# A two-layer graph network on one core: four strided table copies, eight gather tiles per row of edges, and the early sums merged later

**Profiler page.** The page is one execution under the profiler, slowest core; times in us unless marked ns, Lnnn a source line. Parts: engine busy times, 40 slices in busy tenths (PEclk is TensorE's granted clock), DMA queues, the critical chain, the costliest instruction groups (busy, mean ns, idle before and its releaser), DMA issues.

```text
span 3032.8 us, 30735 instructions
## 1 busy us (share of the span) xinstructions
PE 2531.8 (83%) x10731; PEld 1939.2 (64%) x10731; DVE 1719.1 (57%) x3062; ACT 552.5 (18%) x1611; POOL 2005.2 (66%) x2038
## 2 busy tenths in 40 slices
PE   1536777699999999999998789988888888888879
PEld 1123343387877777777776648876677777766767
DVE  5967788555554554455455645544544544444459
ACT  8934444410000000000004740000000000000028
POOL 3038877677777777777771177777777777777740
PEclk8766676599999999999999979999999999999999
DMA  7494333477777777777775989877777777777768
GB/s 213 152 355 128 83 91 91 120 248 247 252 246 246 251 253 245 246 253 251 246 246 174 326 276 319 288 246 254 249 245 249 254 248 246 249 255 246 246 207 273
DMA packets 262320, 706.20 MB, mean 233 GB/s; under 512 B 40014, under 2 KB 130778, under 8 KB 262158
## 3 DMA queue, kind: packets, MB, share of 16 engines
q0 software_dynamic: 159664, 582.80, 60.2%
q1 hardware_dynamic: 102494, 121.33, 12.3%
HBM read 611.29 MB, written 92.69 MB: 232 GB/s over the span
## 4 chain that ended last, share of the span: by engine, by line
PE 45%; DMA 24%; POOL 17%; issue 8%; DVE 3%; SPq 1%; ACT 1%; DVEq 0%; POOLq 0%; ACTq 0%
PE agg_ps L783 35%; DMA rows<-node_rows,src_all 21%; POOL rows L659 11%; PE mm_ps L908 3%; PE mm_ps L825 3%; POOL rows L644 3%; POOL raw_more L644 3%; PE mm_ps L829 2%; DMA raw_more<-node_rows,src_all 2%; SPq L554 1%; DVE work L1255 1%; PE agg_ps L739 1%; DVE work L1258 1%; ACT acc L953 1%; DMA node_rows<-acc 1%
## 5 line engine op out<-in xcount | busy, mean ns | idle before, releaser
L659 POOL DMA_INDIRECT rows<-node_rows,src_all x1773 | 1681.0, 948 | 673.3 <-issue 532.4
L783 PE MATMUL agg_ps<-rows,work 128*128 128x256 f32 (+1 forms) x7486 | 1743.2, 388 | 222.2 <-DMA rows<-node_rows,src_all 219.6
L783 PEld LDWEIGHTS agg_ps<-rows,work 128*128 128x128 f32 x7486 | 1398.8, 192 | 543.2 <-DMA rows<-node_rows,src_all 194.3
L1488 DVE SCALAR_TENSOR_TENSOR acc<-agg_ps,in_first,acc 128x256 f32 (+1 forms) x215 | 104.1, 484 | 1094.7 <-PE agg_ps L783 1080.9
L984 ACT ACTIVATE bn_root<-bn_var 128x2 f32<-128x2 f32 x3 | 0.6, 204 | 2160.1 <-DVE bn_var L1104 2160.1
L1433 DVE TENSOR_TENSOR work<-lane_code,lane_ps 128x1536 f32<-128x1536 f32 x197 | 343.4, 1743 | 0.8 <-DVE lane_code L1411 0.8
L644 POOL DMA_INDIRECT rows<-node_rows,src_all x132 | 159.8, 1210 | 203.5 <-DMA node_rows<-acc 163.6
L908 PE MATMUL mm_ps<-early,work 128*128 128x256 f32 x784 | 173.6, 385 | 19.6 <-ACT work L1053 19.6
L908 PEld LDWEIGHTS mm_ps<-early,work 128*128 128x128 f32 x784 | 139.1, 192 | 54.4 <-issue 23.1
L1053 ACT ACTIVATE work<-acc,bn_shift,bn_scale 128x128 f32<-128x128 f32 x392 | 164.9, 484 | 3.2 <-DVE bn_shift L1115 2.8
L1255 DVE TENSOR_TENSOR work<-work 128x1024 f32<-128x1024 f32 x132 | 161.7, 1225 | 4.3
(11 more groups left out here) (251 smaller groups left out, 1792.6 us busy)
## 6 DMA issues: line engine op xcount, KB each, us to landing
node_rows<-acc SPq DMA_DIRECT2D x141, 260.0 KB, 4.3
rows<-node_rows,src_all POOLq DMA_INDIRECT x1905, 4.3
node_rows<-acc SPq DMA_DIRECT2D x27, 910.0 KB, 4.9
node_rows<-acc SPq DMA_DIRECT2D x126, 130.0 KB, 3.6
acc<-in_x SPq DMA_DIRECT2D x13, 896.0 KB, 11.0
rows<-in_x SPq DMA_DIRECT2D x13, 896.0 KB, 7.5
out<-acc SPq DMA_DIRECT2D x13, 896.0 KB
raw_more<-node_rows,src_all POOLq DMA_INDIRECT x108, 2.9
```

The costliest lines, as they stand in the source:

```text
L659: pool.indirect_dma_start(tile_rows(k, 0, ROWS_OF[t] * DP), None, tables[layer][0:NPOS if layer and g < TWICE and t >= LAST_PAIRED else TA ...
L783: mm = pe.matmul(bank[:, 0:width], hot[:, unit * P:(unit + 1) * P], tile_rows(k, row, width), start=(start and n == 0), stop=(stop and n = ...
L1488: dve.scalar_tensor_tensor(to, agg_ps[g % 2][:, 0:width], lanes[:, g:g + 1], to, ALU.mult, ALU.add).then_inc(sums_added, 1)
```

**Old kernel.**

| what | value |
| --- | --- |
| time, median of 3 runs | 3035.94 us (3034.78 to 3036.76) |
| the profiled execution's own time, its span | 3034.6 us, 3032.8 us |
| PE, PEld busy | 2531.8 us (83%), 1939.2 us (64%) |
| POOL busy | 2005.2 us (66%) |
| DVE busy, ACT busy | 1719.1 us (57%), 552.5 us (18%) |
| DMA | 706.20 MB, mean 233 GB/s |
| POOL's queue of indirect DMAs | 582.80 MB, 60.2% of 16 engines' span |
| the other DMA queue | 121.33 MB, 12.3% |

**Reference program.**

```python
# x: 12500 x 256 float32; src, dst: 212500 edges, sorted by dst (200000 random ones and 12500 self loops)
def _batchnorm(x, gamma, beta):
    mu = jnp.mean(x, axis=0)
    var = jnp.var(x, axis=0)
    return (x - mu) * jax.lax.rsqrt(var + BN_EPS) * gamma + beta
def _gin_conv(x, src, dst, n, W1, b1, gamma, beta, W2, b2):
    agg = jax.ops.segment_sum(x[src], dst, num_segments=n)
    h = x + agg
    h = jax.nn.relu(_batchnorm(h @ W1 + b1, gamma, beta))
    return jax.nn.relu(h @ W2 + b2)
...
h = jnp.maximum(_layernorm(x, axis=-1), 0.0)
# _L0_gnn_ref(h):
h = _batchnorm(h, g0, b0)
h = _gin_conv(h, src, dst, n, W1a, b1a, g1, bt1, W1b, b1b)
h = jax.nn.relu(h)
h = _gin_conv(h, src, dst, n, W2a, b2a, g2, bt2, W2b, b2b)
x = x + jax.nn.relu(h)
```

**Change tried.** Rows of edges hold 1932 edges, so there are 110. Each is 8 tiles of 4, 3, 3, 2, 2, 2, 2 and 1 table rows, with 17 products. The table has copies of strides 3, 4, 5 and 7, and 7 spare places instead of 2 at the end of each partition's blocks. Only the first 13 rows of edges are gathered unsorted. ScalarE copies each of their sums out of PSUM, and VectorE adds them to `acc` in the walk of layer 0, two after each row. In layer 1 the two last tiles (2 and 1 table rows, natural order) of the first 64 rows of edges go first, and the six strided tiles of these rows follow in a second visit. All rows of layer 0's table are stored before its copies. In layer 1 the copies are written by groups of 14 blocks. VectorE's steps that mark pairs and work out table places are rewritten for the four strides (not shown).

```diff
-PITCH = NB + 2
+PITCH = NB + 7
 NPOS = P * PITCH
-STRIDES = (4, 5)
+STRIDES = (3, 4, 5, 7)
 TABLE = (1 + len(STRIDES)) * NPOS + 8
 
 
 
 
-LR = 2006
+LR = 1932
...
-ROWS_OF = [4, 4, 3, 3, 2, 2, 1, 1, 1]
+ROWS_OF = [4, 3, 3, 2, 2, 2, 2, 1]
 T = len(ROWS_OF)
 NT = T * NR
-PAIRED = {0: (2, 3), 1: (2, 3), 2: (1, 2), 4: (0, 1), 5: (0, 1), 3: (1, 2)}
-SAME_ROW = 6
-CODED = list(PAIRED) + [SAME_ROW]
-HOT_AT = {t: 2 * i for i, t in enumerate(PAIRED)}
-FIRST_AT = {0: 12, 1: 13, 2: 14, 3: 15, 6: 16, 7: 17, 8: 18}
-UNITS = 19
-PRODUCTS = [([(0, FIRST_AT[t])] if t in FIRST_AT else []) + [(d, HOT_AT[t] + i) for i, d in enumerate(PAIRED.get(t, ()))]
-            for t in range(T)]
-LAST_PAIRED = max(PAIRED) + 1
-LAST_CODED = max(CODED) + 1
-
-
-
-SINGLE = 7
-PAIR = 4
-NEXT_ROW = 1
+EITHER = {0: (2, 3), 2: (1, 2), 5: (0, 1), 6: (0, 1)}
+ALWAYS = {1: 2, 3: 1, 4: 1}
+CODED = list(EITHER) + list(ALWAYS)
+SHARED = [5, 6]
+CODES_AT = {t: 2 * i for i, t in enumerate(EITHER)}
+ALWAYS_AT = {t: 2 * len(EITHER) + i for i, t in enumerate(ALWAYS)}
+APART_FIRSTS = 5
+FIRST_AT = {**{t: 11 + t for t in range(APART_FIRSTS)}, 7: 16}
+UNITS = 17
+PRODUCTS = [([(0, FIRST_AT[t])] if t in FIRST_AT else [])
+            + [(d, CODES_AT[t] + i) for i, d in enumerate(EITHER.get(t, ()))]
+            + ([(ALWAYS[t], ALWAYS_AT[t])] if t in ALWAYS else []) for t in range(T)]
+LAST_STRIDED = 6
+LAST_CODED = 7
...
-RAWS = 15
-RAW_BLOCKS = 15
+RAWS = 13
...
+MERGED_AT_ONCE = 2
...
-TWICE = 18
-ONLY_PAIRS = range(LAST_PAIRED)
-ONLY_SINGLES = range(LAST_PAIRED, T)
-STORED_FIRST = 3
-COPIES_BESIDE = 5
+TWICE = 64
+ONLY_STRIDED = range(LAST_STRIDED)
+ONLY_NATURAL = range(LAST_STRIDED, T)
...
+GROUP = 2 * CH
+GROUPS = NB // GROUP
+BESIDE = 8 * P
...
+def raws_merged_by(g):
+    return min(RAWS, MERGED_AT_ONCE * (g - RAWS + 1))
...
+        def place_in(stride, q):
+
+            return (1 + STRIDES.index(stride)) * NPOS + q % stride * (NPOS // stride) + q // stride
+
+        def places_of(table, first_row, steps):
+            return bass.AP(table.tensor, table.offset + first_row * DP, [[step * DP, n] for step, n in steps] + [[1, DP]])
+
+        def strided_places(table, stride, b0, b1, of):
+
+            lanes = stride // math.gcd(stride, PITCH)
+            for lane in range(lanes):
+                for first in range(b0, min(b0 + stride, b1)):
                     n = len(range(first, b1, stride))
-                    if n:
-                        yield copy[r, :, first // stride:first // stride + n, :], block_rows(first, b1, stride)
+                    yield (places_of(table, place_in(stride, lane * PITCH + first),
+                                     [(lanes * PITCH // stride, P // lanes), (1, n)]),
+                           of(first, n, stride)[lane:P:lanes])
+
+        def copies_of_blocks(table, b0, b1):
+            for stride in STRIDES:
+                yield from strided_places(table, stride, b0, b1, lambda first, n, step: block_rows(first, first + (n - 1) * step + 1, step))
...
-            copies = copies_of(0)
-            for c in range(LB):
+            for c in range(NCH):
                 store_rows(0, c, h_ready, c + 1)
-            for to, of, stored in islice(copies, sum(COPY_DMAS[:LB])):
-                sp.dma_start(to, of).then_inc(stored, 16)
-            for c in range(LB, NCH):
-                store_rows(0, c, h_ready, c + 1)
-            for to, of, stored in copies:
-                sp.dma_start(to, of).then_inc(stored, 16)
+            for to, of in copies_of_blocks(tables[0], 0, NB):
+                sp.dma_start(to, of).then_inc(copies_stored, 16)
...
-            copies = copies_of(1)
+            copies = copies_by_group()
             for c in range(NCH - 1):
                 store_rows(1, c, y_out, (c + 1) * CH)
-                for to, of, stored in islice(copies, COPIES_BESIDE):
-                    sp.dma_start(to, of).then_inc(stored, 16)
+                rows_beside = 0
+                while c % 2 + c // 2 and rows_beside < BESIDE:
+                    i, to, of = next(copies)
+                    sp.dma_start(to, of).then_inc(group_stored[i], 16)
+                    rows_beside += of.shape[0] * of.shape[1]
             store_last_rows()
-            for to, of, stored in copies:
-                sp.dma_start(to, of).then_inc(stored, 16)
+            for i, to, of in copies:
+                sp.dma_start(to, of).then_inc(group_stored[i], 16)
...
                     for g in range(TWICE):
-                        for t in ONLY_SINGLES:
+                        for t in ONLY_NATURAL:
                             gather(layer, g, t)
-                pool.wait_ge(first_stored, FIRST_DMAS[layer])
-                pool.wait_ge(copies_stored, COPIES_DMAS[layer])
+                    for i in range(GROUPS):
+                        pool.wait_ge(group_stored[i], GROUP_COPIES)
+                else:
+                    pool.wait_ge(copies_stored, COPIES)
...
+            def keep_raw(g):
+
+                act.wait_ge(raw_done, (g + 1) * RAW)
+                act.copy(raw_sum(g), early_ps[g % len(early_ps)][:, 0:D + 1]).then_inc(raw_kept, 1)
...
-            def add_early(g):
-
-                col = dve.value_load(at(early_col, g), min_val=0, max_val=(RAW_BLOCKS - 2) * DP)
-                dve.wait_ge(raw_done, (g + 1) * RAW)
-                if g:
-                    dve.wait_ge(raw_added, 2 * g)
-                for of, lanes in ((col, in_first), (col + DP, in_second)):
-                    to = early[:, bass.ds(of, D + 1)]
-                    dve.scalar_tensor_tensor(to, early_ps[g % len(early_ps)][:, 0:D + 1], lanes[:, g:g + 1], to,
-                                             ALU.mult, ALU.add).then_inc(raw_added, 1)
...
+            def place_shared(hot, lanes, tiles, begun):
+
+                dve.wait_ge(hot_begun, begun)
+                for t in tiles:
+                    both = hot[:, CODES_AT[t] * P:(CODES_AT[t] + 1) * P]
+                    ins = dve.scalar_tensor_tensor(both, lane_ps[:, 0:P], lanes[:, t:t + 1], both, ALU.is_equal, ALU.add)
+                ins.then_inc(onehot_ready, 1)
...
+                def merge_raws(g):
+
+                    for raw in range(raws_merged_by(g - 1), raws_merged_by(g)):
+                        dve.wait_ge(raw_kept, raw + 1)
+                        add_sums(raw, raw_sum(raw), visit(0, g) + 1 + raw)
...
                     for g in range(FIRST_ROW[layer], NR - 1):
                         add_row(g)
                         if g + 2 < NR:
                             place(layer, g + 2)
-                        if layer == 0 and g == RAWS:
-                            shift_of_h()
+                        if layer == 0:
+                            if g == RAWS:
+                                shift_of_h()
+                            merge_raws(g)
+                            if raws_merged_by(g - 1) == RAWS > raws_merged_by(g - 2):
+                                all_merged(g)
```

More of the change, by code:

```diff
@@ L124 @@
 BLOCKS_REACHED = [min(NB, int(LEAST[g] + 2 * NODE_TOL) // P + 2) for g in range(NR)]
-TWICE = 18
-ONLY_PAIRS = range(LAST_PAIRED)
-ONLY_SINGLES = range(LAST_PAIRED, T)
-STORED_FIRST = 3
-COPIES_BESIDE = 5
+TWICE = 64
[4 more added lines that the diff above has]
+BESIDE = 8 * P
 def tiles_of(layer, g):
-    return ONLY_PAIRS if layer and g < TWICE else range(T)
+    return ONLY_STRIDED if layer and g < TWICE else range(T)
 TILES = ([(0, g, t) for g in range(RAWS, NR) for t in range(T)]
-         + [(1, g, t) for g in range(TWICE) for t in ONLY_SINGLES]
+         + [(1, g, t) for g in range(TWICE) for t in ONLY_NATURAL]
          + [(1, g, t) for g in range(NR) for t in tiles_of(1, g)])
@@ L149, in visit, with adds_before, adds_through @@
     return layer * (NR - RAWS + TWICE) + g - FIRST_ROW[layer]
+def raws_merged_by(g):
+    return min(RAWS, MERGED_AT_ONCE * (g - RAWS + 1))
+def adds_before(layer, g):
+    return visit(layer, g) + (raws_merged_by(g - 1) if layer == 0 else RAWS)
+def adds_through(layer, g):
+    return visit(layer, g) + 1 + (raws_merged_by(g) if layer == 0 else RAWS)
 def tiles_up_to(layer, g):
@@ L192 @@
 assert all(ends[PAIR_EARLY - 1:] == PAIR_END[PAIR_EARLY - 1:] and ends[-1] == NR - 1 for ends in PAIR_ENDS)
-assert LEAST[RAWS - 1] + 2 * NODE_TOL < P * (RAW_BLOCKS - 1) and RAW_GROUPS >= NPAIR and RAW % RAW_GROUP == 0
-assert RAWS < TWICE and 0 < LAST_EDGES <= P and 4 * SORT + RAW_INSIDE * DP <= RING * DP
+assert all(min(RAWS, PAIR_END[q] + 1) <= raws_merged_by(PAIR_ENDS[0][q]) for q in range(NPAIR))
+assert all(2 * KC * P * (q % 2 + 1) <= raws_merged_by(PAIR_ENDS[0][q]) * DP for q in range(2))
+assert RAW_GROUPS >= NPAIR and RAW % RAW_GROUP == 0 and 0 < LAST_EDGES <= P and 4 * SORT + RAW_INSIDE * DP <= RING * DP
+assert SRC_CAP > NPOS + UP and all(NPOS % s == 0 and i + 1 == min(s, 6) - 2 for i, s in enumerate(STRIDES))
 assert NB * (QUARTER + 1) <= RING * DP and 4 * SORT <= RING * DP and X_SLOTS * CH * D <= RING * DP
@@ L360, in build @@
```

(124 more changed lines are left out.)

211 lines of the change are left out of this document (82 added, 129 removed).

**Effect.** Faster: a run takes 5.9% less time than it did.

The changed kernel takes 2856.36 us (2855.33 to 2858.5) against 3035.36 us before, a ratio of 0.9412 with an interval of 0.9395 to 0.9428. That is 179 us less. The forecast of 2920 us (2880 to 2965) had the sign and too small a gain.

What follows compares the result with a forecast made beforehand. The prediction took the walks as bound by the number of gathers, 1.25 us each. Its terms gave 3036 - 54 - 92 + 5 - 15 + 37 + 5 = 2922 us, stated as 2920 us, between 2880 and 2965 us.

Steps and rivals of the forecast that it cites:

- The sorting stage: Before layer 0's walk: 32 fewer unsorted gathers, 30 fewer VectorE additions with their waits, more marking steps; -15 us.
- this limit: In both walks: the number of gathers sets the time, one per 1.25 us on GpSimd, not the bytes.
- Walk of layer 0: Layer 0's gathers: 776 instead of 819 at 1.25 us, -54 us, with 5 us added for merges; -49 us.
- Walk of layer 1: Layer 1's gathers: 880 instead of 954 at 1.25 us, -92 us, with 37 us added for copies; -55 us.
- VectorE's merges of the unsorted sums: In layer 0's walk: four short VectorE additions in each of seven rows, counted as 5 us more.
- The wait for the copies: In layer 1's walk: 63 MB at 319 GB/s take 197 us against 160 us of natural gathers; 37 us more.
- two chains: End of sorting before layer 0's walk: unsorted gathers last at 567 us, VectorE's words at 559 us, close together.
- The rival it named: Stride-4 copies at half rate slow gathers: layer 1 waits 150 us more, layer 0's unsorted 30; about 3100 us; slower 0.04.
- The dense product between the walks: Between layer 0's and layer 1's walks: denser writes beside the dense product cost perhaps 5 us.
- the end after the last gather: From layer 1's last gather to the kernel's end: the forecast had no term, 0 us.

**Why the prediction was right in direction and too small.**

**The main cause.** The kernel gained 177 us of span because it issues fewer indirect gathers and starts them sooner. Both walks are paced by GpSimd at 1.25 us for each gather, and 117 gathers fewer (1773 to 1656) took 125 us off the two walks, after 27.4 us of new waiting for the copies. The sorting stage ends with the unsorted gathers, which take longer (1.55 us each before, 1.66 us after); 32 of these 240 went, the rest start 35 us sooner, and the stage lost 64 us. For the walks, adding one gather of a single table row to each of the changed kernel's 207 rows of edges (97 in layer 0, 110 in layer 1) gave 3119.62 us against 2856, with a span 262 us longer where 207 x 1.25 = 259. Cutting each gather to one table row, with 12% fewer products, left the pace at 240 gathers in 300 us (107 instead of 254 GB/s). The prediction read this limit rightly from the steady stretches before.

**Walk of layer 0: -49 forecast, -58.7 measured.** The prediction took 43 gathers at 1.25 us, 54 us, and took back 5 us for VectorE's merges of the unsorted sums. The 776 gathers took 970.2 us, 1.250 us each, so the merges cost nothing there. Before, it was 1.256 us each, which is the other 5 us.

**Walk of layer 1: -55 forecast, -66.4 measured.** The 74 gathers at 1.25 us are 92 us. The wait for the copies was put at 37 us and is 27.4 us, since gathers and copies together moved 343 GB/s while both ran (331 with the wait) where the sum used 319. That the wait is the copies' bytes is shown by two runs. With 26 MB more copies per layer it grew by 80 us and the gathers in front of it took 13 us longer, and with gathers of one table row it fell to 8.3 us.

**The sorting stage: -15 forecast, -64.3 measured.** This is the step that failed, and it holds 49 of the 63 us by which the spans' sum missed. The prediction saw two chains end close together (unsorted gathers at 567 us, VectorE's words at 559 us) and counted 15 us for all that changes in both: 32 gathers and 30 VectorE additions with their waits gone, more marking steps. It gave no working for the 15 us, though 32 gathers at its own 1.25 us are 40 us; the number fits a view of the two chains as separate limits, with VectorE's soon in front. In fact VectorE's chain was late because it waited for the unsorted sums: fourteen waits of 99.0 us in all, of which the prediction had given the length of one, 10.4 us. Without them it finished at 460 us. Three things then shorten the stage:

- All table rows are stored ahead of the strided copies, so the first unsorted gather starts at 161 instead of 196 us. This alone, in the kernel before, gave 3017.07 us against 3041.89, 25 us less, with the walk starting 24.4 us sooner. The prediction has no term for this reordering, though the diff shows it.
- Two unsorted rows fewer. With 15 instead of 13 of them the changed kernel starts its walk 41.8 us later, has a walk of layer 0 that is 16 us shorter and takes 21 us more in all (0.9481 against 0.9412 of the kernel before). With the 24.4 us above, that is 66.2 us, against 64.3 measured.
- ScalarE keeps the sums. This is no third saving to add; it is what lets the other two count in full. With VectorE waiting for the sums again and adding them, the changed kernel started its walk 19.6 us later (538.5 us) and took 15 us more. Taken in the other order, that leaves 64.3 - 24.4 - 19.6 = 20.3 us for the two rows and the rewritten marking steps; no run has these two without the relief, so this share is an estimate.

**The rival it named.** It feared that the doubled copies would run at half rate and also slow the unsorted gathers. In layer 1 copies and gathers together moved 343 GB/s and the wait was 27.4 us, and 26 MB more copies left the end of the unsorted gathers at 505.0 us.

**Small terms.** The dense product between the walks grew by 7.3 us (5 forecast) and the end after the last gather by 4.8 us (none forecast). No run shows where either comes from.

**What to carry to other kernels.**

Price a gather stage by its number of indirect DMAs once the trace shows one pace at different bytes (1.25 us at 254, 286 and 107 GB/s here), and let each fetch more neighbours. When two chains end a few microseconds apart, add up every wait of the one on the other before calling both limits: a chain that is only held back moves along with the other. Look in the diff for plain reorderings of stores too, since what they let start earlier may be worth as much as the work that is removed.

**What the runs showed of the hardware.**

An indirect gather took GpSimd 946 ns and 0.30 us to the next, whether it fetched one table row per partition or up to four.

The 0.30 us and the 946 ns are those of the walks. The unsorted gathers are slower, and what slows them is VectorE. In the changed kernel their pace from 200 to 300 us, while VectorE mostly marks pairs with steps of 1.23 and 2.29 us over 2048 columns, is 48 in 100 us; it is 32 in 50 us beside sorting steps of 1.22 us, and 33 in 40 us once VectorE stands idle. With half as many strided copies again in the queue (four strides, two of them twice), so that the DMA engines are fully loaded in all three stretches, it is 48, 32 and 33 as well. Timeline of the changed kernel:

```profile
247.09 2.02 POOL L668 DMA_INDIRECT rows<-node_rows,src_all  x1 [0.31 <-issue]
248.33 2.29 DVE L1322 SCALAR_TENSOR_TENSOR rows<-rows 128x2048 f32<-128x2048 f32 x1
249.42 2.58 POOL L668 DMA_INDIRECT rows<-node_rows,src_all  x1 [0.30 <-issue]
...
325.42 1.23 DVE L1271 TENSOR_TENSOR work<-work 128x1024 f32<-128x1024 f32 x1
326.50 0.96 POOL L668 DMA_INDIRECT raw_more<-node_rows,src_all  x1 [0.30 <-issue]
326.56 1.22 DVE L1274 TENSOR_TENSOR work<-work 128x1024 f32<-128x1024 f32 x1
```

In the changed kernel, 20 unsorted gathers start beside a VectorE step of about 2.3 us, and all of them take 1.94 to 3.16 us. Of the 135 that start beside a sorting step of 1.22 us, 45 take longer than in the walks, nearly all 1.97 us, and the others 0.95 us. All 36 that start after VectorE's last word step take 0.95 us. The changed kernel with VectorE waiting for the sums again shows that it is VectorE and not the time: there VectorE stands still from 238.3 to 254.5 us, and the gathers take 0.95 us where those above took 2.02 and 2.58:

```profile
246.94 0.95 POOL L671 DMA_INDIRECT raw_more<-node_rows,src_all  x1 [0.30 <-issue]
248.20 0.95 POOL L671 DMA_INDIRECT raw_more<-node_rows,src_all  x1 [0.30 <-issue]
249.45 0.95 POOL L671 DMA_INDIRECT raw_more<-node_rows,src_all  x1 [0.30 <-issue]
```

So a wait of VectorE lets the gathers through faster; in that run the unsorted gathers ended at 500.7 us, 4 us sooner than in the changed kernel. In the walks VectorE is busy half the time and the gathers stay at 946 ns; there its one-hot steps read one input from PSUM (`lane_ps`).

The Trainium skill, SBUF — State Buffer, section "Who interferes with whom", says that a VectorE instruction with two SBUF inputs contends with a GpSimd instruction that reads SBUF, and that one with at most one SBUF input, outside the 2-port modes, does not. The trace agrees on the second half, with 0.946 us beside the one-hot steps, and on the first with 1.94 to 3.16 us beside the steps of about 2.3 us; beside the sorting steps of 1.22 us, which have two SBUF inputs too, 45 of 135 gathers were longer.
